# Half of the query projection moved from ahead of attention into attention, in a transformer layer on eight cores

## The chip, the cores and the metric

One Trainium2 chip, all 8 of its cores, one program on every core. The time is the device time of the slowest core in microseconds. A run is one execution; the profile is of one further execution and shows the slowest of the eight cores.

## The reference

Two sequences of 8192 tokens, width 1024, float32. One layer with attention and a mixture of experts side by side on the same normalised input:

```python
xn = _layernorm(x, axis=-1)
x = x + _L0_attn_ref(xn, Wq, Wk, Wv, Wo, bo) + _L0_ffn_ref(xn, ...)

# attention: 16 heads of 64
q, k, v = (x @ Wq), (x @ Wk), (x @ Wv)          # split into heads
scores = jnp.where(causal, q @ k.T / 8, -inf)
ctx = softmax(scores) @ v
out = ctx @ Wo + bo

# experts: 8 of inner width 512, top 2 by a sigmoid gate, and a shared one of 1024
scores = sigmoid(xf @ gate_w.T + lb_bias)
topw, topi = top_k(scores, 2)
wmean = (topw * m).sum() / max(cnt, 1)          # per expert, over all tokens that chose it
out = sum over e of where(chosen, mlp_e(xf) * wmean, 0) + mlp_shared(x)
```

## The kernel before, in words

Four cores share a sequence; each owns 2048 of its 8192 tokens (32 of every 128), so that all have the same causal work. A core makes K and V for its whole sequence (16 chunks of 512 tokens, written to memory as `k_spill` and `v_spill`), normalises, and gathers the statistics of the router for both sequences. Then come four stages, in this order on TensorE (PE, `pe_program`):

1. **Queries** (L766 to L777). 32 blocks: head pair `hp` of 8, times 4 quarters of 512 own tokens. A block is eight matmuls of 512 columns into `psK`, and ACT copies it into `q_sb` (L1067). Beside it DVE works out the routing of tokens to experts: the choices, then (L1268 to L1320) positions, `idx1`, `idx2` and `widx`. For the second half DVE needs counts that PE makes in `dispatch_counts` (L750), placed after block 24; its input `mmo` waits for 16 small transfers on SP's queue (`m1o`, `m2o`, `rs_o`, `nm_o`, L1483 to L1491).
2. **Attention** (L838 to L859). A group `q` is a head pair and a quarter of the queries; the four groups of a head pair have 9, 25, 41 and 57 units, 132 in all, 1056 over 8 head pairs. A unit is 128 keys (on the diagonal two pieces), for two heads: scores into `psS` (PE, L791), one exponential of 1024 columns on ACT into one of the buffers `pt` (L1078), on the last 9 units of a group a mask on POOL (L551), contexts into `psO` (PE, L811) and row sums into `psL` (PE, L824). PE's order is written out by a loop: scores of unit n, then for odd n the contexts of units n-3 and n-2, for even n the row sums of n-4 and n-3. The scores of unit n wait for the exponential of n-2, since there are two `psS`. ACT may run on until it needs a `pt` whose row sums aren't made (L1077).
   At a group's end DVE copies the row sums (L1340), PE spreads them over the partitions with a float32 matmul (`close`, L834, ahead of which the next group's unit 4 is summed), DVE takes the reciprocal (L1344) and writes the context (L1346). The contexts of group q+2 wait for that.
   POOL's program runs through the same groups: nine masks, then two scatters of token rows, loads that round expert weights, and at the start (L508) the output weights `wo`. SP loads K and V of the head pairs into two rings (`load_pair`, L1499), the first after the small transfers, and transposes the sorted token blocks.
3. **Output projection**, 4. **experts** and the shared one, and the sum of the results.

`wq_sb` first holds chunks of the other sequence, then the query weights, then the five `pt` and the three `xt`.

## Time and profile before

| what | value |
|---|---|
| median of 3 runs | 2179.25 us (2178.72 to 2334.89) |
| the profiled execution, its own time | 2170.89 us |
| its span, slowest of 8 cores (core 5) | 2169.0 us (others from 2158.1) |
| PE busy | 2000.3 us, 92% |
| ACT busy | 1354.5 us, 62% |
| DVE busy | 616.0 us, 28% |
| POOL busy | 291.0 us, 13% |

The busy shares are means over stages with different limits. A matmul's time in the rows is from its start to its modelled end; matmuls that follow each other overlap, so the distance between starts is what PE needs. An exponential's rows overlap likewise. The span begins with the first instruction of the core; what is outside it (1.9 us here) is launch and end.

### The profile page before, as it was taken

How to read it: one execution, taken by the hardware profiler on the slowest of the kernel's cores; microseconds unless marked ns; L12 is line 12 of the kernel's file. 1: busy time of each engine (PE TensorE's matmuls, PEld its weight loads, DVE VectorE, ACT ScalarE, POOL GpSimd, SP SyncE). 2: the span in 40 equal slices, each digit the busy share in tenths (PEclk: the TensorE clock that was granted, in tenths of full speed). 3: DMA queues.
4: the chain of work that ended last, by engine and by line, in shares of the span. 5: the costliest groups of instructions: out<-in, count | busy, mean ns of one | idle time of the engine just before them, and what ended most of it. 6: DMA issues, size and time to landing. Idle time of an engine off the chain costs nothing.

```text
span 2169.0 us, 32940 instructions; the slowest of 8 cores (2158.1 to 2169.0 us)
## 1 busy us (share of the span) xinstructions
PE 2000.3 (92%) x13792; PEld 832.7 (38%) x13792; DVE 616.0 (28%) x660; ACT 1354.5 (62%) x1587; POOL 291.0 (13%) x526
## 2 busy tenths in 40 slices
PE   5999999999999889898989999999898999999987
PEld 2444444444432222222222222222223466656533
DVE  3553443544521021212112011110202222222347
ACT  3555555555369999899998999999991011112110
POOL 2000000000012111312211020111001011111032
PEclk9999999999999999999999999999999999999999
DMA  9866666564375292754739465450105796664686
GB/s 147 180 163 153 141 163 151 134 161 125 87 187 96 74 178 50 161 112 95 144 60 173 113 146 136 127 136 12 59 1 200 225 318 237 205 213 148 198 285 243
DMA packets 144356, 322.09 MB, mean 148 GB/s; under 512 B 63888, under 2 KB 96656, under 8 KB 132240
## 3 DMA queue, kind: packets, MB, share of 16 engines
q0 software_dynamic: 22896, 126.93, 29.8%
q1 hardware_dynamic: 121312, 193.04, 28.4%
q8 instruction: 110, 1.80, 0.3%
q14 instruction: 38, 0.31, 0.1%
HBM read 315.67 MB, written 141.03 MB: 211 GB/s over the span
## 4 chain that ended last, share of the span: by engine, by line
PE 53%; ACT 26%; issue 13%; DMA 5%; DVE 2%; ACTq 0%; POOL 0%; SPq 0%; PEldq 0%; POOLq 0%; PEld 0%; DVEq 0%
ACT qw L1078 22%; PE psK L690 10%; PE psV L702 7%; PE psS L791 5%; PE psGx L899 4%; PE psD L927 4%; PE psUx L899 4%; PE psO L811 3%; PE psK L770 3%; ACT x L989 2%; PE psGx L939 2%; PE psUx L939 2%; PE psD L950 2%; PE psL L824 2%; PE psL L834 1%
## 5 line engine op out<-in xcount | busy, mean ns | idle before, releaser
L1078 ACT ACTIVATE qw<-psS 128x1024 bf16<-128x1024 f32 (+1 forms) x1056 | 965.1, 1157 | 46.9 <-PE psS L791 45.9
L791 PE MATMUL psS<-qw,kring 64*128 64x512 bf16 (+15 forms) x2560 | 416.2, 349 | 81.0 <-ACT qw L1078 79.1
L811 PE MATMUL psO<-qw,vring 128*64 128x512 bf16 (+15 forms) x2560 | 339.2, 354 | 19.5 <-DVE cw L1346 11.5
L791 PEld LDWEIGHTS psS<-qw,kring 64*128 64x128 bf16 x2560 | 106.3, 93 | 437.9 <-ACT qw L1078 393.5
L1088 ACT ACTIVATE sg<-psGx 128x512 bf16<-128x512 f32 x78 | 46.7, 598 | 353.4 <-PE psUx L899 249.1
L824 PE MATMUL psL<-qw,ones_blk 128*32 128x512 bf16 (+12 forms) x2560 | 230.9, 351 | 1.8
L690 PE MATMUL psK<-xnp,wk_sb 128*128 128x512 bf16 x1008 | 229.8, 382 | 1.7 <-ACT kev L1009 1.7
L702 PE MATMUL psV<-wv_sb,xnp 128*128 128x512 bf16 x1024 | 226.7, 379 | 1.0
L551 POOL TENSOR_TENSOR qw<-qw,msk_sb 128x128 bf16<-128x128 bf16 (+1 forms) x288 | 114.4, 400 | 821.0 <-ACT qw L1078 818.9
L1340 DVE COPY l_sb<-psL 128x512 f32<-128x512 f32 (+1 forms) x32 | 22.1, 690 | 690.8 <-PEq L856 690.8
L1009 ACT CAST kev<-psK 128x512 bf16<-128x512 f32 x128 | 74.8, 586 | 139.7 <-PE psK L690 137.2
L811 PEld LDWEIGHTS psO<-qw,vring 128*64 128x64 bf16 x2560 | 98.2, 108 | 156.5 <-issue 113.7
L1344 DVE RECIPROCAL rl_sb<-psL 128x512 f32<-128x512 f32 x32 | 107.5, 3358 | 169.2 <-PE psL L834 169.2
L702 PEld LDWEIGHTS psV<-wv_sb,xnp 128*128 128x128 bf16 x1024 | 98.9, 98 | 125.3 <-ACT vev L1018 8.7
L690 PEld LDWEIGHTS psK<-xnp,wk_sb 128*128 128x128 bf16 x1008 | 96.9, 101 | 121.4 <-ACT kev L1009 9.4
L1018 ACT CAST vev<-psV 128x512 bf16<-128x512 f32 x128 | 75.0, 586 | 94.9 <-PE psV L702 94.5
L824 PEld LDWEIGHTS psL<-qw,ones_blk 128*32 128x32 bf16 x2560 | 63.5, 93 | 137.2 <-issue 133.9
L899 PE MATMUL psGx<-xsT,qw 128*128 128x256 bf16 x736 | 91.5, 279 | 10.6 <-issue 7.4
L899 PE MATMUL psUx<-xsT,qw 128*128 128x256 bf16 x736 | 89.1, 275 | 0.0
L927 PE MATMUL psD<-qw,h 128*128 128x512 bf16 x368 | 86.0, 380 | 0.0
L899 PEld LDWEIGHTS psGx<-xsT,qw 128*128 128x128 bf16 x736 | 73.2, 100 | 25.8 <-issue 8.7
L1159 DVE TENSOR_TENSOR xnp<-xc,rs_sb 128x1024 bf16<-128x1024 f32 x64 | 78.4, 1225 | 2.2
(207 smaller groups left out, 1570.6 us busy)
## 6 DMA issues: line engine op xcount, KB each, us to landing
ys<-ysb SPq DMA_DIRECT2D x46, 512.0 KB, 6.0
qw<-x_o POOLq DMA_DIRECT2D x16, 1024.0 KB, 8.6
k_spill<-kev SPq DMA_DIRECT2D x32, 512.0 KB, 3.5
v_spill<-vev SPq DMA_DIRECT2D x32, 512.0 KB, 6.2
kring<-k_spill SPq DMA_DIRECT2D x8, 2048.0 KB, 12.2
vring<-v_spill SPq DMA_DIRECT2D x8, 2048.0 KB, 30.6
wgu_d<-wexp POOLq DMA_DIRECT2D x16, 1024.0 KB, 24.1
xch<-x_b POOLq DMA_DIRECT2D x15, 1024.0 KB, 10.5
```

The lines of the kernel that those rows point to most:

```text
L551: g.tensor_tensor(own, own, by, ALU.mult).then_inc(s_msk, 1)
L690: ins = t.matmul(psK[n % 2][:, :], wk_sb[:, dc * D + hp * 128: dc * D + hp * 128 + 128], xnp[ci % 2][:, dc * 512:(dc + 1) * 512], start=(d ...
L702: ins = t.matmul(psV[n % 2][:, :], xnp[ci % 2][:, dc * 512 + jt * 128: dc * 512 + jt * 128 + 128], wv_sb[:, dc * D + gi * 512: dc * D + gi ...
L791: ins = t.matmul(psS[n % 2][:, h * 512 + c0: h * 512 + c0 + 512 - q0], kring[rb][h * 64:h * 64 + 64, kt * 128:kt * 128 + 128], q_sb[h * 64 ...
L811: t.matmul(psO[q % 2][h * 64:h * 64 + 64, q0:512], vring[rb][:, kt * 128 + h * 64: kt * 128 + h * 64 + 64], pt[n % 5][:, h * 512 + c0: h * ...
L824: ins = t.matmul(psL[q % 2][at:at + 32, q0:512], ones_blk[:, :], pt[n % 5][:, h * 512 + c0: h * 512 + c0 + 512 - q0], start=(u == strip // ...
L899: ins = t.matmul(dst[:, half * 256:half * 256 + 256], wgu[w][:, col:col + 128], xsT[w][:, dc * 256:(dc + 1) * 256], start=(dc == 0), stop= ...
L927: ins = t.matmul(psD[hc][:, :], h_sb[w][:, ic * 256 + j * 128: ic * 256 + j * 128 + 128], wdn[w][:, ic * D + hc * 512: ic * D + hc * 512 + ...
L939: ins = t.matmul(dst[:, :], w[:, dc * 2 * IE + ic * 128: dc * 2 * IE + ic * 128 + 128], xn_own[:, dc * T + tb * 512: dc * T + tb * 512 + 512],
L1078: a.activation(bass.AP(qw, 8 * T + (n % 5) * 1024, [[QW, 128], [512, 2], [1, wide]]), bass.AP(psS[n % 2], 0, [[1024, 128], [512, 2], [1, w ...
L1159: v.tensor_tensor(xnp[ci % 2][:, p * 1024:(p + 1) * 1024].rearrange("p (c w) -> p c w", c=2), xc[p % 2].ap().rearrange("p (c w) -> p c w", ...
L1344: v.reciprocal(rl_sb[:, :], psL[q % 2][:, :]).then_inc(s_rl, 1)
```

## The change

- The query blocks ahead of attention are those of head pairs 0 to 3 (16 of 32; `QFRONT = 4`). `wq` is laid out by head pair, so its first half is all they need. The counts of the routing follow after block 14.
- The blocks of head pair hp + 1, for hp from 3 to 6, are made within attention of head pair hp, two in its group of 41 units and two in that of 57. A block is cut into four parts of two matmuls; a part stands right behind the scores of its unit (units 14, 17, 20, 23 and 27, 30, 33, 36 of the shorter group, 14, 19, 24, 29 and 34, 39, 44, 49 of the longer). They go to the bank `psX`, and DVE copies a finished block to `q_sb`. POOL loads the weights of one head pair at a time into `wq_next`.
- Row sums have one bank (`psL`); the other, `psX`, takes the spread sums of `close` and the query blocks in turn. A group's first row sum waits for DVE's copy of the group before, and the loop of row sums stops at a group's end until the next even unit.
- Seven buffers of exponentials. `xt` and the transposed blocks move into the memory of `wo`, whose loads move to POOL's group 28, behind the last transposed block.
- SP loads the first 2048 columns of K and V for head pair 0 as soon as they are stored, ahead of the small transfers, and the rest behind these; the first group waits for the former only, the second for the latter. DVE's copy `sc_row` stands ahead of the positions.

```diff
+    NPT = 7
+    QFRONT = 4
+        xt = [wo_sb[:, i * 1024:(i + 1) * 1024] for i in range(3)]
+        xst = wo_sb[:, 4 * 1024:6 * 1024]
+        pt = [wq_sb[:, i * 1024:(i + 1) * 1024] for i in range(NPT)]
+        wq_next = wq_sb[:, 7 * 1024:8 * 1024]
-        psL = [ps(m, f"psL{i}", [128, 512]) for i in range(2)]
+        psL = ps(m, "psL", [128, 512])
+        psX = ps(m, "psX", [128, 512])
...
+    def q_blocks(q):
+        hp, g = q // NQB, q % NQB
+        if not (QFRONT - 1 <= hp < 7 and g >= 2):
+            return []
+        first, step, gap = (14, 3, 13) if g == 2 else (14, 5, 20)
+        return [(hp + 1, 2 * (g - 2) + k, [first + k * gap + step * p for p in range(4)])
+                for k in range(2)]
...
# POOL
-        load_half(wo_sb, wo, 0, s_wo)
-        load_half(wo_sb, wo, 1, s_wo)
...
+            if q % NQB == NQB - 1 and QFRONT <= q // NQB + 1 < 7:
+                g.wait_ge(s_qmm, q_blocks_through(q))
+                load_query_weights(q // NQB + 2)
+            if q == NGRP - 4:
+                g.wait_ge(s_xsd, 16 * NBLK)
+                load_half(wo_sb, wo, 0, s_wo)
+                load_half(wo_sb, wo, 1, s_wo)
...
# PE
-        for n in range(8 * NCHO):
+        for n in range(QFRONT * NCHO):
...
-            if n == 6 * NCHO:
+            if n == QFRONT * NCHO - 2:
                 dispatch_counts()
...
# row_sums
+            if u == 0 and q:
+                t.wait_ge(s_lc, q)
...
# close
             t.wait_ge(s_lc, q + 1)
-            t.matmul(psL[q % 2][:, :], sel_f[0:rows, :], l_sb[0:rows, :],
+            t.wait_ge(s_rl, q)
+            t.wait_ge(s_qc, q_blocks_through(q))
+            t.matmul(psX[:, :], sel_f[0:rows, :], l_sb[0:rows, :],
...
+        def query_part(q, hp, tc, part):
+            block = (hp - QFRONT) * NCHO + tc
+            if part == 0:
+                t.wait_ge(s_wqn, 16 * (hp - QFRONT + 1))
+                t.wait_ge(s_rl, q)
+                t.wait_ge(s_qc, block)
+            for dc in (2 * part, 2 * part + 1):
+                ins = t.matmul(psX[:, :], wq_next[:, dc * 128:dc * 128 + 128],
+                               xn_own[:, dc * T + tc * 512: dc * T + tc * 512 + 512],
+                               start=(dc == 0), stop=(dc == 7))
+            if part == 3:
+                ins.then_inc(s_qmm, 1)
...
                 scores(q, u)
+                for hp, tc, beside_units in q_blocks(q):
+                    if u in beside_units:
+                        query_part(q, hp, tc, beside_units.index(u))
...
-                for m in (n - 4, n - 3):
-                    if 0 <= m < len(order):
-                        q, u = order[m]
-                        row_sums(q, u, 2 * (u % 2) if q % NQB else 0).then_inc(s_pav, 1)
-                        if u == NU[q % NQB] - 1:
-                            t.drain().then_inc(s_grp, 1)
-                        if q >= 1 and u == 4:
-                            close(q - 1)
+                while summed < min(n - 2, len(order)):
+                    q, u = order[summed]
+                    row_sums(q, u, 2 * (u % 2) if q % NQB else 0).then_inc(s_pav, 1)
+                    summed += 1
+                    if q >= 1 and u == 4:
+                        close(q - 1)
+                    if u == NU[q % NQB] - 1:
+                        t.drain().then_inc(s_grp, 1)
+                        break
...
# ACT
-                if n >= 5:
-                    a.wait_ge(s_pav, n - 4)
+                if n >= NPT:
+                    a.wait_ge(s_pav, n - NPT + 1)
...
# DVE
+            for k, (nhp, tc, _) in enumerate(q_blocks(q)):
+                v.wait_ge(s_qmm, q_blocks_through(q - 1) + k + 1)
+                v.tensor_copy(q_sb[:, nhp * T + tc * 512: nhp * T + tc * 512 + 512],
+                              psX[:, :]).then_inc(s_qc, 1)
             v.wait_ge(s_grp, q + 1)
...
# SP, ahead of the small transfers
+        load_first(0, own, s_ring_q)
         sy.wait_ge(s_ws, 1)
...
# and behind them
+        load_first(own, PFX - own, s_ring[0])
         sy.wait_ge(s_mm, 256)
-        load_pair(0)
```

On PE, at the end of the queries, before: `psK` is the query block, the three matmuls between are the counts of the routing.

```order
L770 MATMUL psK0<-xn_own,qw 128x512 [waits s_kev]
L770 MATMUL psK0<-xn_own,qw 128x512 x7
L753 MATMUL psM2<-wsum,ones_col_f 1x16 [waits s_ws]
L756 MATMUL psTt<-mmo,tri 128x128 [waits s_mmo]
L757 MATMUL psM1<-mmo,ones_mat 128x128
L770 MATMUL psK1<-xn_own,qw 128x512 [waits s_kev]
L770 MATMUL psK1<-xn_own,qw 128x512 x7
L770 MATMUL psK0<-xn_own,qw 128x512 [waits s_kev]
L770 MATMUL psK0<-xn_own,qw 128x512 x7
```

And now:

```order
L807 MATMUL psK0<-xn_own,qw 128x512 [waits s_kev]
L807 MATMUL psK0<-xn_own,qw 128x512 x7
L790 MATMUL psM2<-wsum,ones_col_f 1x16 [waits s_ws]
L793 MATMUL psTt<-mmo,tri 128x128 [waits s_mmo]
L794 MATMUL psM1<-mmo,ones_mat 128x128
L807 MATMUL psK1<-xn_own,qw 128x512 [waits s_kev]
L807 MATMUL psK1<-xn_own,qw 128x512 x7
L828 MATMUL psS0<-qw,kring0 128x512 [waits s_ring_q,s_vev,s_kev]
L828 MATMUL psS0<-qw,kring0 128x512
L828 MATMUL psS1<-qw,kring0 128x480 x2
```

Ten blocks fewer stand ahead of the counts, and one block instead of seven between them and the first scores.

On PE, in the 41-unit group of head pair 3, the scores of unit 14 (`psS0`), a row-sum slot, and the next scores, before:

```order
L791 MATMUL psS0<-qw,kring1 128x512 [waits s_exp]
L791 MATMUL psS0<-qw,kring1 128x512
L824 MATMUL psL0<-qw,ones_blk 32x512 x4
L791 MATMUL psS1<-qw,kring1 128x512 [waits s_exp]
L791 MATMUL psS1<-qw,kring1 128x512
```

And now, with the first part of a query block into `psX`:

```order
L828 MATMUL psS0<-qw,kring1 128x512 [waits s_exp]
L828 MATMUL psS0<-qw,kring1 128x512
L886 MATMUL psX<-xn_own,qw 128x512 [waits s_qc,s_rl,s_wqn]
L886 MATMUL psX<-xn_own,qw 128x512
L863 MATMUL psL<-qw,ones_blk 32x512 x4
L828 MATMUL psS1<-qw,kring1 128x512 [waits s_exp]
L828 MATMUL psS1<-qw,kring1 128x512
```

Two matmuls and a wait for three semaphores stand between the scores and the row sums; the next scores come behind both.

On POOL, from the last load of query weights to the first masks (L551) of attention, before:

```order
L433 DMA qw<-wq 128x4096 [waits s_strip]
L433 DMA cw<-wo 128x4096 [waits s_kst1,s_vst0,s_kst0,s_vst1,s_idx,s_vev]
L433 DMA cw<-wo 128x4096
L551 TENSOR_TENSOR qw<-qw,msk_sb 128x2x32 [waits s_exp,s_zero]
L551 TENSOR_TENSOR qw<-qw,msk_sb 128x2x2x32 [waits s_exp] x7
```

And now (masks at L580):

```order
L462 DMA qw<-wq 128x1024 [waits s_strip]
L580 TENSOR_TENSOR qw<-qw,msk_sb 128x2x32 [waits s_vst0,s_vst1,s_kst1,s_zero,s_kst0,s_exp,s_idx,s_vev]
L580 TENSOR_TENSOR qw<-qw,msk_sb 128x2x2x32 [waits s_exp] x7
L580 TENSOR_TENSOR qw<-qw,msk_sb 128x2x32 [waits s_exp]
L553 DMA wgu_d<-wexp 64x8192
```

The two loads of `wo` are gone from between, and the wait for the indices (`s_idx`) stands at the first mask itself.

## Rows read from the trace of the kernel before

**Rows 1.** The groups by line, whole span of the slowest core, columns as on the profile's page

```profile
L1078 ACT ACTIVATE qw<-psS 128x1024 bf16<-128x1024 f32 (+1 forms) x1056 | 965.1, 1157 | 46.9 <-PE psS L791 45.9
...
L770 PE MATMUL psK<-xn_own,qw 128*128 128x512 bf16 x256 | 55.6, 379 | 0.0
...
L1340 DVE COPY l_sb<-psL 128x512 f32<-128x512 f32 (+1 forms) x32 | 22.1, 690 | 690.8 <-PEq L856 690.8
```

**Rows 2.** The timeline of ACT in attention: start us, length us, what, [idle before <-releaser]

```profile
754.02 1.02 ACT L1078 ACTIVATE qw<-psS 128x1024 bf16<-128x1024 f32 x1 [2.19 <-PE psS L791]
...
764.43 2.07 ACT L1078 ACTIVATE qw<-psS 128x1024 bf16<-128x1024 f32 x2 [1.49 <-PE psS L791]
...
1304.78 36.49 ACT L1078 ACTIVATE qw<-psS 128x1024 bf16<-128x1024 f32 x40 [0.68 <-PE psS L791]
1341.63 52.66 ACT L1078 ACTIVATE qw<-psS 128x1024 bf16<-128x1024 f32 x58 [0.36 <-PE psS L791]
```

**Rows 3.** The timeline of all engines around a close (group of 41 to 57 units)

```profile
1339.49 0.39 PE L791 MATMUL psS<-qw,kring 64*128 64x512 bf16 x2
...
1339.81 0.40 PE L824 MATMUL psL<-qw,ones_blk 128*32 128x512 bf16 x4
...
1340.14 1.13 PE L834 MATMUL psL<-l_sb,sel_f 128*128 128x512 f32 x2
...
1341.20 0.39 PE L791 MATMUL psS<-qw,kring 64*128 64x512 bf16 x2
1341.30 3.36 DVE L1344 RECIPROCAL rl_sb<-psL 128x512 f32<-128x512 f32 x1 [4.09 <-PE psL L834]
...
1342.07 0.39 PE L791 MATMUL psS<-qw,kring 64*128 64x512 bf16 x2
...
1342.72 0.39 PE L791 MATMUL psS<-qw,kring 64*128 64x512 bf16 x2
...
1346.38 0.39 PE L791 MATMUL psS<-qw,kring 64*128 64x512 bf16 x2 [0.20 <-ACT qw L1078]
```

**Rows 4.** The timeline of all engines, last queries and first units of attention

```profile
566.48 43.33 PE L770 MATMUL psK<-xn_own,qw 128*128 128x512 bf16 x200
...
591.74 0.23 DVE L1265 TENSOR_TENSOR mmo<-m1o,m2o 128x128 bf16<-128x128 bf16 x1 [2.19 <-DMA nm_o<-nm_sb]
...
609.74 0.20 PE L753 MATMUL psM<-wsum,ones_col_f 128*1 128x16 f32 x2
...
610.19 0.29 DVE L1268 COPY nm_sb<-psTt 128x128 f32<-128x128 f32 x1 [18.21 <-PE psM L757]
...
618.29 0.17 DVE L1320 CAST widx<-ebf 128x23 uint32<-128x23 f32 x1
...
618.99 1.06 POOL L433 DMA_DIRECT2D cw<-wo  x2 [78.56 <-DVE widx L1320]
...
624.18 3.78 ACT L1078 ACTIVATE qw<-psS 128x1024 bf16<-128x1024 f32 x4
...
625.35 0.30 POOL L551 TENSOR_TENSOR qw<-qw,msk_sb 128x64 bf16<-128x64 bf16 x1 [5.30 <-ACT qw L1078]
...
626.71 1.07 PE L811 MATMUL psO<-qw,vring 128*64 128x512 bf16 x6
...
628.36 1.02 ACT L1078 ACTIVATE qw<-psS 128x1024 bf16<-128x1024 f32 x1 [0.41 <-PE psS L791]
...
629.87 1.02 ACT L1078 ACTIVATE qw<-psS 128x1024 bf16<-128x1024 f32 x1 [0.48 <-PE psS L791]
```

**Rows 5.** The timeline of SP's DMA queue, start of attention and last third

```profile
591.80 0.34 SPq L1503 DMA_DIRECT2D kring<-k_spill  x1
...
1458.94 0.32 SPq L1534 DMA_DIRECT2D xsT_d<-qw  x1
```

**Rows 6.** Windows of 2 us: length, busy PE PEld DVE ACT POOL, clock, DMA share, GB/s

```profile
604.00:606.00 2.00, 2.00 (x11) 0.91 (x10) 0.00 (x0) 0.59 (x1) 0.00 (x0) 1.00 0.67 287
...
626.00:628.00 2.00, 1.83 (x12) 0.64 (x14) 0.00 (x0) 1.95 (x3) 0.85 (x2) 0.50 0.93 225
```

More of the change, by code:

```diff
@@ L155, in build_nc @@
         vev = [sb(m, f"vev{i}", [128, 4 * 512], BF16) for i in range(2)]
+        x2 = [sb(m, f"x2{i}", [128, 4 * 512], BF16) for i in range(2)]
+        xc = [sb(m, f"xc{i}", [128, 1024], F32) for i in range(2)]
         gw_sb = sb(m, "gw_sb", [128, 8 * NE], BF16)
@@ L414, in unit0, with q_blocks_through @@
         return (q // NQB) * NUH + sum(NU[:q % NQB])
+    def q_blocks(q):
[5 more added lines that the diff above has]
+                for k in range(2)]
+    def q_blocks_through(q):
+        return sum(len(q_blocks(i)) for i in range(q + 1))
     def masked0(q, u):
@@ L435, in load_half, with load_query_weights @@
                         ).then_inc(signal, 16)
+        def load_query_weights(hp):
+            g.dma_start(out=wq_next, in_=bass.AP(wq, hp * D, [[8 * D, 128], [1, D]])
+                        ).then_inc(s_wqn, 16)
         g.dma_start(out=gw_sb[:, :], in_=gwT[:, :]).then_inc(s_gw, 16)
@@ L1063, in act_program @@
                     a.activation(sgt[:, :], lgt[:, :], AF.Sigmoid).then_inc(s_sig, 1)
-        for n in range(8 * NCHO):
+        for n in range(QFRONT * NCHO):
             hp, tc = n // NCHO, n % NCHO
@@ L1343, in dve_program @@
                 v.wait_ge(s_ctx, q)
-            v.reciprocal(rl_sb[:, :], psL[q % 2][:, :]).then_inc(s_rl, 1)
+            v.reciprocal(rl_sb[:, :], psX[:, :]).then_inc(s_rl, 1)
             v.wait_ge(s_rl, q + 1)
@@ L1508, in load_pair, with load_first @@
                          ).then_inc(s_ring[rb], 16)
+        for half in range(2):
+            sy.wait_ge(s_kst[half], 16 * NCH)
+            sy.wait_ge(s_vst[half], 16 * NCH)
+        sy.wait_ge(s_own, NCH)
+        own = 16 * 128
+        def load_first(at, width, signal):
+            for ring, spill in ((kring[0], k_spill), (vring[0], v_spill)):
+                sy.dma_start(out=ring[:, at:at + width],
+                             in_=bass.AP(spill, at, [[PFX, 128], [1, width]])
+                             ).then_inc(signal, 16)
+        load_first(0, own, s_ring_q)
+        sy.wait_ge(s_ws, 1)
+        for j in range(4):
+            for mask, dst in ((x2[0], m1o), (x2[1], m2o)):
+                sy.dma_start(out=dst[32 * j:32 * j + 32, :].rearrange("p (t e) -> p t e", e=NE),
+                             in_=bass.AP(mask, j * NE, [[2048, 32], [8 * NE, NQT], [1, NE]])
+                             ).then_inc(s_mm, 16)
+            for stat, dst in ((rs_t, rs_o), (nm_t, nm_o)):
+                sy.dma_start(out=dst[32 * j:32 * j + 32, :],
+                             in_=stat[0:32, j * NQT:(j + 1) * NQT]).then_inc(s_mm, 16)
+        load_first(own, PFX - own, s_ring[0])
         sy.wait_ge(s_mm, 256)
-        load_pair(0)
+        sy.wait_ge(s_ws, 2)
         sy.wait_ge(s_sc, 1)
```

67 lines of the change are left out of this document (33 added, 34 removed).

## The prediction

> **What bounds the kernel now.** I read the groups by line first. ACT's exponentials [rows 1] are 1056 units, 965.1 us busy with 46.9 us of idle time before them: 1012 us, attention from its first to its last unit, so ACT sets that stage. The queries before it [rows 1] are 256 matmuls on PE without idle time. ACT only copies them out, so PE sets that stage. A saving counts in full there; in attention it counts only as far as ACT's idle time changes.
>
> The timeline of ACT in attention [rows 2] comes next: runs of 40 or 58 exponentials without a break, 36.49 / 40 = 0.912 us a unit, between gaps of 0.36 to 2.19 us. So PE has room inside a run, and the question is how much. The timeline around a group's close [rows 3] tells it. PE alternates two kinds of slot: scores then row sums, and scores then two contexts. Where ACT holds nothing up, scores to scores is 1342.72 - 1342.07 = 0.65 us with row sums and 1342.07 - 1341.20 = 0.87 with contexts. Against 0.912, PE has 0.26 us to spare in the first kind and 0.04 in the second. The close puts 1341.20 - 1340.14 = 1.06 us into a slot: its next scores start at 1341.20 instead of 1339.49 + 0.91 = 1340.40, 0.80 late, and ACT idles 0.36 [rows 2]. So ACT forgives about 0.44 us of lateness.
>
> Last, the timeline of the start of attention [rows 4], for the routing chain that runs beside the queries.
>
> **The change part by part.**
>
> *Sixteen query blocks leave the stage in front of attention.* 25 blocks take 609.74 - 566.48 = 43.26 us [rows 4], 1.73 each, so 16 are **27.7 us**, all on the path. ACT's copies of them sat beside PE's work and give nothing more.
>
> *The same 128 matmuls in attention.* There are 64 parts, four head pairs of sixteen. A part is two matmuls of 512 columns, 2 x 55.6 / 256 = 0.43 us [rows 1]. To that comes what a change of kind costs PE: the next kind starts 0.32 us after the scores [rows 3], though both score matmuls (on two halves of the rows, side by side) need the 0.22 us of one; the 0.10 to 0.11 above it is the change. A part costs 0.54 us. It adds 0.28 us of lateness in a row-sum slot and 0.50 in a context slot; plain slots take off 0.26 and 0.04. In groups of 41 units the parts stand at units 14, 17, 20, 23 and 27, 30, 33, 36, kinds in turn. Stepping from 0 with ACT idling for what exceeds 0.44, the four parts in context slots give 0.06 + 0.18 + 0.06 + 0.18 = 0.48 us. In groups of 57, five units apart, four times 0.06 = 0.24. That is 0.72 a head pair, **2.9 us** over four. The lower end is 0 (no cost of the change). The upper end is the larger gap that a close left, 0.68 [rows 2], for each of the 64: 43.5 us. I take 2.9, since it comes from the row nearest in kind: twice a part's length cost 0.36.
>
> The Trainium skill speaks against this edit: TensorEngine Tiling (Array Packing), section Tiling Modes, says that changing the tiling mode, not just the tile, drains TensorE. Scores use half the rows, contexts half the columns, the new parts the whole array. The trace agrees as far as it goes: 0.32 where 0.22 would do [rows 3]. Without the drain a part would be 0.43, no slot would exceed 0.44 and this term would be 0; with it the term is the 2.9 above.
>
> *Waits added with them.* A part's first matmul waits for the last reciprocal, since both use psX. In rows 3 that reciprocal ends at 1341.30 + 3.36 = 1344.66, and the scores of unit 14 in that group start at 1346.38: 1.7 us to spare, nothing. Behind such a wait the next scores would queue, and ACT. One bank of row sums makes a group's first row sum wait for DVE's copy of the group before; that row sum now stands two units later where it stood beside the old group's last, and in the other groups it already did. Two units are 1.8 us, the copy 0.69 [rows 1]: nothing, and seven buffers cover the two units. The sixteen copies by DVE, 0.69 each, run while DVE waits for groups to end.
>
> *The start of attention.* Today the indices are ready at 618.29 + 0.17 = 618.46, POOL goes on 0.53 later, and the first mask at 625.35 waits only for its exponential [rows 4]. The counts now go to PE after 15 blocks instead of 25: 566.48 + 15 x 1.73 = 592.4. Their input is ready at 591.74 + 0.23 = 591.97, so PE just does not wait. DVE starts 0.45 later (610.19 against 609.74) and needs 8.27 us (610.19 to 618.46), some 0.2 more (an estimate, about one such short instruction) for the row copy moved ahead: 601.4. The first mask starts at 601.9 and ends at 602.2. The first exponential moves to 624.18 - 27.7 = 596.5, and the first context, 2.53 us behind it [rows 4], would come at 599.0. It waits to 602.2, and the second for its own mask, some 0.4 more. PE's later scores, so ACT, stand behind it: **3.5 us** given back. The chain is built of measured durations, so I put its lower end at 2.5. The upper end: the first transfer of K and V, 1 MB, is a quarter of the pair that was issued at 591.80 [rows 5] and was still moving 287 GB/s in 604 to 606 [rows 6], so 3.4 us of some 13.5; if the small routing transfers came later by all of that, the cost would be 6.9. A low clock also follows idle time here: 0.50, so 1.2 GHz, in 626 to 628 [rows 6], with exponentials 629.87 - 628.36 = 1.51 apart [rows 4]. I expect it for about as long as now; four more units at 0.6 us would add 2.4.
>
> *Loads.* The rest of the first pair's K and V, 3 MB, is issued at about 591 and by the rate above lands by 603, and attention's tenth unit needs it near 609: nothing. The two loads of the output weights (1.06 us on POOL [rows 4]) no longer stand ahead of the first mask, which the chain above has counted. They now stand behind POOL's masks of group 28 and wait for the sorted blocks; the last of these was issued at 1458.94 [rows 5], and that group begins 132 x 0.912 = 120 us before attention's end at 624.18 + 1012 = 1636, so at 1516: nothing queues. Three loads of query weights stand ahead of a head pair's first masks. One adds to a wait that exists (the 2.19 in rows 2, POOL late after its scatters): half of the 1.06 us that two loads took, **0.5 us**. At the other two POOL has no scatter.
>
> The sum is -27.7 + 2.9 + 3.5 + 0.5 = -20.8 us. The profiled execution took 2170.89 us (span 2169.0), so 2150.1. The median of the three runs is 2179.25, 8.4 above it, and I carry the difference over: **2158.5 us**, 0.95% less. Two per cent, about what a measurement of this kernel can tell from no change, is 43.6 us, and this is half of it.
>
> **The rivals.** *Parts do not fit, slower than before.* PE's queue is in order, so a part late by more than ACT forgives stops ACT itself. The place is the two long groups of head pairs 3 to 6. The gain is gone from (27.7 - 4.0) / 64 = 0.37 us a part; with the 0.68 of rows 2 for each it is 43.5 instead of 2.9, so 2199. For it: the contexts' slot has only 0.04 us free. Against: a close of twice the length left 0.36 and was caught up within a few slots. Chance 0.07.
>
> *Routing sets the start.* The chain's transfers lie behind the new 1 MB, PE waits for the counts ahead of the last query block, and the low clock lasts longer: 3.4 + 2.4 more, 2164. For it: the counts' input has half a microsecond in hand. Against: the small transfers are issued for 12 us after K and V have been stored, and the 1 MB can be done before. Chance 0.14.
>
> *Buffers give more than the queries.* If seven buffers let ACT run through half of its 46.9 us of idle time, 23 more, 2135. Against: the gaps of 1.49 to 2.19 [rows 2] are PE waiting at a context, with the next scores behind it in the same order; buffers of exponentials do not move scores ahead. Chance 0.03.
>
> *It does not do what it says.* The queries inside attention could cost just what they saved, through group waits on psX that I count at nothing: near 2179. Chance 0.06.
>
> **How the numbers follow.** The forecast keeps 0.70. Its own terms run from 0 + 2.5 + 0 (2154) to some 9 + 6.9 + 0.5 (2168, at 0.14 us a part). With routing and part of the third and fourth cases, 2148 to 2178 should hold it 8 times in 10. Faster by over 2% needs 2135.7 or less, the edge of the buffer case: 0.02. Slower by over 2% needs 2222.8, beyond even 0.68 a part: 0.02. Within: 0.96.
>
> **What would show it.** Right: 128 query matmuls ahead of attention, the first exponential near 596.5 us and a gap of about 3 us before the fifth; exponentials 0.91 apart through the runs with parts, and ACT idle of some 46.9 + 3.5 + 2.9 + 0.5 = 54 us in all; the part's first matmul without a wait. Wrong: ACT gaps above 0.3 us at most parts; an idle PE ahead of the counts; a wait on DVE at a group's first row sum or at a part; a wait for the rest of K and V at the tenth unit; ACT's idle total well below 46.9.

## The result, and the profile of the changed kernel

| what | before | changed |
|---|---|---|
| median | 2179.25 us | 2156.41 us (four runs, 2154.94 to 2158.97) |
| ratio, 95% interval | | 0.9902 (0.9887 to 0.9917) |
| the same kernel measured again, below | | 0.9894 (0.9862 to 0.9925) |
| profiled execution, its own time | 2170.89 us | 2154.94 us |
| its span, slowest core | 2169.0 us | 2153.1 us (core 1; others from 2138.7) |

The kernel became 1.0% faster, within the 2% of the forecast and 2 us from the 2158.5. Some runs show a lower granted clock on the cores of one die and take longer, as the 2334.89 us among the three of before; the ratios and the times of the experiments leave them out. The working behind the forecast is less good than its number: between the two profiled executions lie 15.95 us, where the sum had 20.8. The median of before lay 8.4 us above its profiled execution and I carried that over; the median of the changed kernel lies 1.5 above its own. That the two misses cancel is luck.

Exponentials can be counted along ACT's timeline, so that the same stretch is compared on all eight cores of each trace. Medians over the cores, in us ("closes" are the gaps that [rows 2] show at groups' ends):

| stretch | before | forecast | changed |
|---|---|---|---|
| ACT's first copy of queries to the first exponential | 55.77 | -27.7 | 28.15 |
| first exponential to first close (17 units) | 17.69 | +3.5 | 19.86 |
| close to close, 41-unit group of head pairs 3 to 6 | 36.83 | +0.48 | 37.51 |
| boundary of head pairs 3 and 4, from the close in the 57-unit group of the one to that in the 25-unit group of the other | 65.06 | +0.24 and +0.5 | 67.60 |
| attention, first exponential to the end of the last | 1011.06 | +6.9 | 1018.93 |

Groups by line of the changed kernel, slowest core, columns as in [rows 1]:

```profile
L1146 ACT ACTIVATE qw<-psS 128x1024 bf16<-128x1024 f32 (+1 forms) x1056 | 968.8, 1100 | 52.3 <-PE psS L828 48.4
...
L886 PE MATMUL psX<-xn_own,qw 128*128 128x512 bf16 x128 | 38.7, 384 | 0.0
...
L807 PE MATMUL psK<-xn_own,qw 128*128 128x512 bf16 x128 | 28.0, 379 | 0.0
```

Half of the query matmuls are gone from the front (L807) and stand inside (L886), without idle time ahead of them. ACT's idle time rose from 46.9 to 52.3 us, near the 54 forecast. But its busy time rose too, from 965.1 to 968.8, for the same 1056 exponentials: time is lost there that the idle column doesn't show.

The start of attention, timeline of the changed kernel (answers to [rows 4]):

```profile
567.48 26.06 PE L807 MATMUL psK<-xn_own,qw 128*128 128x512 bf16 x120
592.93 0.23 DVE L1333 TENSOR_TENSOR mmo<-m1o,m2o 128x128 bf16<-128x128 bf16 x1 [2.36 <-DMA nm_o<-nm_sb]
593.47 0.20 PE L790 MATMUL psM<-wsum,ones_col_f 128*1 128x16 f32 x2
...
597.55 3.77 ACT L1146 ACTIVATE qw<-psS 128x1024 bf16<-128x1024 f32 x4
602.02 0.17 DVE L1390 CAST widx<-ebf 128x23 uint32<-128x23 f32 x1
602.33 1.46 POOL L580 TENSOR_TENSOR qw<-qw,msk_sb 128x64 bf16<-128x64 bf16 x4 [60.90 <-DVE widx L1390]
602.78 1.06 PE L848 MATMUL psO<-qw,vring 128*64 128x512 bf16 x6 [2.63 <-POOL qw L580]
604.43 1.02 ACT L1146 ACTIVATE qw<-psS 128x1024 bf16<-128x1024 f32 x1 [3.10 <-PE psS L828]
```

The queries began 1.0 us later on this core than on that of [rows 4]; with that taken off, each step stands within 0.6 us of the forecast: first exponential 596.6 for 596.5, mask 601.3 for 601.9, first context 601.8 for 602.2, and a gap of 3.10 us for about 3 before the fifth exponential.

ACT in the long groups of head pairs 5 (with parts) and 7 (without), against [rows 2]:

```profile
1284.98 37.16 ACT L1146 ACTIVATE qw<-psS 128x1024 bf16<-128x1024 f32 x40 [0.68 <-PE psS L828]
1322.50 53.30 ACT L1146 ACTIVATE qw<-psS 128x1024 bf16<-128x1024 f32 x58 [0.36 <-PE psS L828]
...
1537.19 36.47 ACT L1146 ACTIVATE qw<-psS 128x1024 bf16<-128x1024 f32 x40 [0.68 <-PE psS L828]
```

The gaps between the runs are the old ones. The runs themselves are longer: 37.16 against 36.47 for 40 exponentials, 53.30 against 52.66 [rows 2] for 58, with no break in them. One looks in vain for idle time; the exponentials stand a little further apart. PE around a part, once in a slot with contexts and once in one with row sums (head pair 3):

```profile
1068.98 0.39 PE L828 MATMUL psS<-qw,kring 64*128 64x512 bf16 x2 [0.20 <-ACT qw L1146]
1069.31 0.61 PE L886 MATMUL psX<-xn_own,qw 128*128 128x512 bf16 x2
1069.84 0.62 PE L848 MATMUL psO<-qw,vring 128*64 128x512 bf16 x4
1070.40 0.39 PE L828 MATMUL psS<-qw,kring 64*128 64x512 bf16 x2
...
1073.74 0.39 PE L828 MATMUL psS<-qw,kring 64*128 64x512 bf16 x2
1074.06 0.60 PE L886 MATMUL psX<-xn_own,qw 128*128 128x512 bf16 x2
1074.60 0.40 PE L863 MATMUL psL<-qw,ones_blk 128*32 128x512 bf16 x4
1074.93 0.39 PE L828 MATMUL psS<-qw,kring 64*128 64x512 bf16 x2
```

The exponentials beside them, picked singly from ACT's timeline; the first two belong to the first part, the others to the second:

```profile
1069.68 1.09 ACT L1146 ACTIVATE qw<-psS 128x1024 bf16<-128x1024 f32 x1
1070.83 1.02 ACT L1146 ACTIVATE qw<-psS 128x1024 bf16<-128x1024 f32 x1
...
1074.46 1.06 ACT L1146 ACTIVATE qw<-psS 128x1024 bf16<-128x1024 f32 x1
1075.37 1.07 ACT L1146 ACTIVATE qw<-psS 128x1024 bf16<-128x1024 f32 x1
```

The pace of an unbroken run is 0.905 us from start to start ((52.61 - 1.02) / 57 in the run of 58 without parts below, taking the last row's length off). Behind the part in the context slot it is 1.15, 0.24 more; behind the other 0.91, nothing. A gap of 0.06 between two rows (1069.68 + 1.09 to 1070.83) is all that one would see.

### The profile page after: what moved, and what is told of

Read it like the earlier page. It is cut to its first block, busy times and chain, and to the rows that moved or that the text cites. A ratio compares the mean times of both kernels' runs of the same rounds, so it can differ in the third digit from the quotient of the medians.

```text
span 2153.1 us, 32992 instructions; the slowest of 8 cores (2138.7 to 2153.1 us)
## 1 busy us (share of the span) xinstructions
PE 1995.4 (93%) x13792; PEld 825.7 (38%) x13792; DVE 626.8 (29%) x676; ACT 1348.3 (63%) x1571; POOL 292.1 (14%) x529
## 4 chain that ended last, share of the span: by engine, by line
PE 59%; ACT 23%; issue 8%; DMA 7%; DVE 3%; POOL 0%; SPq 0%; ACTq 0%; PEldq 0%; POOLq 0%; PEld 0%; DVEq 0%
ACT qw L1146 19%; PE psK L727 10%; PE psS L828 8%; PE psV L739 6%; PE psO L848 6%; PE psGx L967 4%; PE psD L995 4%; PE psUx L967 4%; PE psL L863 3%; ACT x L1057 2%; PE psGx L1007 2%; PE psUx L1007 2%; PE psD L1018 2%; PE psX L875 2%; DMA xch<-x_b 1%
## 5 line engine op out<-in xcount | busy, mean ns | idle before, releaser
L1146 ACT ACTIVATE qw<-psS 128x1024 bf16<-128x1024 f32 (+1 forms) x1056 | 968.8, 1100 | 52.3 <-PE psS L828 48.4
L848 PE MATMUL psO<-qw,vring 128*64 128x512 bf16 (+15 forms) x2560 | 338.1, 354 | 16.6 <-DVE cw L1418 11.5
L580 POOL TENSOR_TENSOR qw<-qw,msk_sb 128x128 bf16<-128x128 bf16 (+1 forms) x288 | 114.4, 400 | 879.3 <-ACT qw L1146 816.3
L1416 DVE RECIPROCAL rl_sb<-psX 128x512 f32<-128x512 f32 x32 | 107.4, 3358 | 162.7 <-PE psX L875 162.7
```

Of the source, the lines that this page charges most:

```text
L580: g.tensor_tensor(own, own, by, ALU.mult).then_inc(s_msk, 1)
L848: t.matmul(psO[q % 2][h * 64:h * 64 + 64, q0:512], vring[rb][:, kt * 128 + h * 64: kt * 128 + h * 64 + 64], pt[n % NPT][:, h * 512 + c0: h ...
L1146: a.activation(bass.AP(qw, 8 * T + (n % NPT) * 1024, [[QW, 128], [512, 2], [1, wide]]), bass.AP(psS[n % 2], 0, [[1024, 128], [512, 2], [1, ...
L1416: v.reciprocal(rl_sb[:, :], psX[:, :]).then_inc(s_rl, 1)
```

## The experiments

Each edit is to the changed kernel, where nothing else is said. Where only stretches are compared there is one run. The long groups agree within 0.05 us on most cores; the start scatters between cores by up to 1.3 us and a boundary by up to 5, and attention's length with them.

**Parts left out.**

```diff
     def q_blocks(q):
-        if not (QFRONT - 1 <= hp < 7 and g >= 2):
-            return []
+        return []
...
-            qcol = (q // NQB) * T + g * 512
+            qcol = (q // NQB) % QFRONT * T + g * 512
```

> Left out: the query blocks of heads 8 to 15; these heads use the queries of heads 0 to 7, so the output is not the reference's. The loads of the query weights stay. In the changed kernel the 40 exponentials between the two closes of a 41-unit group take 37.51 us in head pairs 3 to 6 (36.83 in the pairs without parts), and the stretch of a 57-unit group with the nine units behind it 63.6 to 65.0 (before: 63.05 to 64.5). Theory A, the parts alone cost this, 0.69 and 0.53 us a group: 36.83 and 63.05 to 64.5 in all of them, attention shorter by 4 x 1.22 = 4.9 us. Rival, the one bank of row sums or the waits on psX cost it: the 41-unit groups of head pairs 3 to 6 stay above 37.2, attention shorter by under 2 us. The boundary from head pair 3 to 4 is alike under both, since the load of weights stays.

Measured: 36.83 us at the 41-unit groups of head pairs 3 to 6, 62.92 or 64.40 at the boundaries of head pairs 4 to 7, attention 1013.28 (median of the cores) against 1018.93: 5.65 less. The parts alone cost what the long groups lost. Run by run it is 0.69 or 0.70 a group (36.46 against 37.16, 52.61 against 53.30), eight groups, 5.5 us. One bank and the waits of `close` on psX cost nothing here; the boundaries of head pairs 4 to 7 are even 0.1 shorter than before. DVE's copies are left out with the parts; the next run has them, and its 57-unit groups are as short. The boundary of head pairs 3 and 4 stays long (66.77 to 70.40).

**Parts in row-sum slots only, and in context slots only.**

```diff
-        first, step, gap = (14, 3, 13) if g == 2 else (14, 5, 20)
-        return [(hp + 1, 2 * (g - 2) + k, [first + k * gap + step * p for p in range(4)])
-                for k in range(2)]
# row sums
+        units = [14, 18, 22, 26, 30, 34, 36, 38] if g == 2 else [15, 19, 23, 27, 31, 35, 39, 43]
# contexts
+        units = [15, 19, 23, 27, 31, 35, 37, 39] if g == 2 else [14, 18, 22, 26, 30, 34, 38, 42]
+        return [(hp + 1, 2 * (g - 2) + k, units[4 * k:4 * k + 4]) for k in range(2)]
```

> All parts stand in slots with row sums, four units apart (the last three of the 41-unit group two apart). Theory A, ACT forgives 0.27 us of lateness and no more: a part makes the next scores 0.28 late in such a slot and 0.50 in one with contexts, so only the latter cost, some 0.24 each. Then the 41-unit groups with parts take 36.83 to 37.1 instead of 37.51, and the 57-unit ones give back their 0.53; attention shorter by 3.2 to 4.9 us. Rival B, a part costs the same in either kind of slot, through the change of kind on PE: 37.51 stays, attention unchanged within 0.5.

> All parts stand in slots with contexts. Theory A: eight times 0.24 in a group instead of four, less the 0.28 that the group's end gives back: 1.64 instead of 0.69 and 0.53, so 38.4 to 38.6 between the closes of a 41-unit group, and attention longer by some 4 x 2.0 = 8 us. Rival B, the kind of slot doesn't matter: 37.51 stays, attention unchanged within 0.5. The recorded step (ACT forgives 0.44): 0.06 a part in either arrangement of widely spaced parts, so 37.3 and attention shorter by 1 to 2.

ACT's timeline, head pair 5, core 0, without parts, with all in row-sum slots, with all in context slots:

```profile
1276.97 36.46 ACT L1145 ACTIVATE qw<-psS 128x1024 bf16<-128x1024 f32 x40 [0.68 <-PE psS L827]
1313.80 52.61 ACT L1145 ACTIVATE qw<-psS 128x1024 bf16<-128x1024 f32 x58 [0.36 <-PE psS L827]
```

```profile
1277.39 36.91 ACT L1145 ACTIVATE qw<-psS 128x1024 bf16<-128x1024 f32 x40 [0.68 <-PE psS L827]
1314.66 52.61 ACT L1145 ACTIVATE qw<-psS 128x1024 bf16<-128x1024 f32 x58 [0.36 <-PE psS L827]
```

```profile
1282.60 37.94 ACT L1145 ACTIVATE qw<-psS 128x1024 bf16<-128x1024 f32 x40 [0.68 <-PE psS L827]
1320.89 53.97 ACT L1145 ACTIVATE qw<-psS 128x1024 bf16<-128x1024 f32 x58 [0.36 <-PE psS L827]
```

The same eight parts cost nothing, 0.70 (as changed) or 1.36 in the 57-unit group, by the slot alone. In row-sum slots of the 41-unit group they cost 0.45; there three stand two units apart, and by the sizes of the prediction two of them meet a slot that is still 0.24 late. Theory A's direction holds and the same price in either slot does not; its sizes were 0.1 to 0.2 off (37.27 from close to close against 36.83 to 37.1 expected, 38.30 against 38.4 to 38.6; most of the parts in context slots cost 0.21, with starts 1.11 apart). Attention is 3.2 us shorter with row-sum slots and 6.3 longer with context slots (1015.7 and 1025.2 against 1018.9); 3.2 to 4.9 and some 8 were expected.

**The wait for the indices, from ahead of the first mask to ahead of the first scatter.**

```diff
         g.wait_ge(s_vev, 8 * NCH)
-        g.wait_ge(s_idx, 3)
...
         def scatter(tt):
+            if tt == 0:
+                g.wait_ge(s_idx, 3)
```

> POOL's wait for the routing indices moves from ahead of the first mask to ahead of the first scatter. Theory: the gap of 3.1 us before the fifth exponential is the first context waiting for that mask, behind the indices; it goes to some 0.4 us, and the stretch from the first exponential of attention to the first one behind the first close (17 exponentials) goes from 19.5 to 20.4 us back to the 16.7 to 18.0 of the kernel before, attention shorter by 2 to 3 us. Rival 1, the context waits for the counts and the row copy on DVE or for K and V: the gap stays. Rival 2, the stretch of low clock that followed the idle time gets longer without the stop: less than 1 us is won.

Measured: 16.69 to 17.95 us to the first close, median 16.78 against 19.86. ACT's timeline at the start, core 1:

```profile
597.65 4.74 ACT L1147 ACTIVATE qw<-psS 128x1024 bf16<-128x1024 f32 x5
```

The gap before the fifth exponential is gone: the wait for the indices is the whole of it. Attention as a whole became only 1.2 us shorter (1017.8 against 1018.9), not 2 to 3; the first boundary alone took 67.6 us here and 66.4 in the changed kernel, within what boundaries scatter.

**The changed kernel again.**

> The changed kernel once more, beside the kernel before on the same chip, as the measure for the next two. Both theories: 2153 to 2160 us, 0.7 to 1.1% below the kernel before; in attention 37.51 us for the 41-unit groups with parts, 19.5 to 20.4 from the first exponential to the first close, 67.4 to 67.7 at most cores for the boundary from head pair 3 to 4.

Measured: 2151.97 us (2151.14 to 2155.50), just under the 2153 to 2160 expected, with the second ratio of the table above. The stretches came again: 37.52 us, 19.61 to 20.72, and 67.56 to 67.66 at seven cores (69.60 at one).

**All queries in front again.** The rest of the change stays; `QFRONT = 8`, both halves of the weights loaded ahead, the counts behind block 24.

> Undoes one part of the change: all 32 query blocks stand ahead of attention again, the rest (one bank of row sums, seven buffers, K and V sooner, the output weights later) stays. Theory: the move of the queries is all that pays and all that costs. First exponential 55.8 us after the first copy of queries instead of 28.15; the 41-unit groups 36.83, the boundary of head pairs 3 and 4 back to 65 to 66, the stretch to the first close 16.7 to 18; the time within 4 us of the kernel before. Rival, the buffers and the bank give or cost something of their own: more than 5 us off the kernel before, with attention shorter or longer than its 1005 to 1012 us by as much.

Measured: 2177.3 and 2177.6 us, beside 2170.5 to 2180.7 of the kernel before. First exponential 55.77 behind the first copy, 16.77 to the first close, 36.83 in the 41-unit groups, attention 1012.5. Buffers, bank and earlier loads have no gain of their own that these runs can tell.

**Three edits together.** Parts in row-sum slots, the indices' wait at the first scatter, and POOL's other work of a head pair's last group behind the next group's masks:

```diff
+            if q % NQB == NQB - 1 and q < NGRP - 1:
+                continue
+            for p in ([q - 1, q] if q and q % NQB == 0 else [q]):
+                if 2 <= p < NQT + 2:
+                    scatter(p - 2)
...
```

> Three edits to the changed kernel: parts only in row-sum slots (as in e2), the wait for the indices at the first scatter (as in e4), and POOL's scatters, weight rounds and query-weight loads of a head pair's last group postponed to behind the masks of the next group of nine units. Theory: the boundaries of the first five head pairs are long (65 to 70 us against 62.9 to 64.4 later) because nine masks queue behind that work on POOL; postponed, all of them come to 62.9 to 64.5, some 2 to 4 us less for each of four or five. With 2.9 from the start and 2 to 3 from the slots: attention at 1000 to 1006 us instead of 1015 to 1021, and a time of 2136 to 2146. Rival, POOL is not what holds these boundaries (the one bank, the scatters' traffic): they stay at 65 to 69, and the time is 2148 to 2153.

Measured: 2137.98 us (2134.78 to 2148.12), ratio 0.9826 (0.9791 to 0.9860); attention 1000.9. The boundaries of all head pairs are 62.92 to 64.40 (one 65.66), those of the first four had been 64.9 to 69.6. The first two edits, each alone above, left these at 64.9 to 70.0, so it is the third: POOL's queue is what made them long.

**The load of the query weights alone, one group later.**

```diff
-            if q % NQB == NQB - 1 and QFRONT <= q // NQB + 1 < 7:
+            if q % NQB == 0 and QFRONT <= q // NQB < 7:
                 g.wait_ge(s_qmm, q_blocks_through(q))
-                load_query_weights(q // NQB + 2)
+                load_query_weights(q // NQB + 1)
```

> Only the load of a head pair's query weights moves: from ahead of that head pair's first masks to behind the masks of its first group. Theory: its 0.6 us on POOL stands behind two scatters and a weight round at the boundary from head pair 3 to 4 and makes the first masks late there; that stretch goes from 67.4 to 67.7 to 65.6 to 66 at most cores (65.06 of the kernel before and 0.5 for the parts), attention shorter by some 2 us. Rival, the stretch is long for its parts or for the first wait on query weights: it stays at 67.4 to 67.7. At the next two boundaries, without scatters, both expect nothing.

A miss. The boundary takes 67.11 to 69.84 us, not 65.6 to 66. In the changed kernel POOL's timeline there reads (slowest core):

```profile
1110.08 1.06 POOL L547 DMA_INDIRECT xs<-cw,idx  x1 [0.17 <-issue]
...
1113.46 0.58 POOL L462 DMA_DIRECT2D qw<-wq  x1
...
1114.03 1.49 POOL L580 TENSOR_TENSOR qw<-qw,msk_sb 128x64 bf16<-128x64 bf16 x4
...
1116.13 1.02 ACT L1146 ACTIVATE qw<-psS 128x1024 bf16<-128x1024 f32 x1 [1.62 <-PE psS L828]
```

The load stands in the way as thought: on core 4 the gap ahead of the head pair's first exponentials is 2.55 us in the changed kernel and 1.78 without the load. PE's wait for the first mask is 0.56 of these 0.77 us (2.52 against 1.96), the length of the load; behind it PE's scores run at the low clock already. But the gap is the smaller part of the price. Core 4 of this run, and core 4 of the kernel with all queries in front, which has the same gap; timeline and windows of 2 us (columns as in [rows 6]):

```profile
1106.42 1.02 ACT L1146 ACTIVATE qw<-psS 128x1024 bf16<-128x1024 f32 x1 [1.78 <-PE psS L828]
...
1109.22 1.02 ACT L1146 ACTIVATE qw<-psS 128x1024 bf16<-128x1024 f32 x1 [0.51 <-PE psS L828]
```

```profile
1104.00:1106.00 2.00, 0.76 (x8) 0.33 (x9) 0.00 (x0) 0.65 (x1) 1.99 (x6) 1.00 0.70 246
...
1108.00:1110.00 2.00, 2.00 (x20) 0.66 (x16) 0.00 (x0) 1.49 (x2) 0.42 (x1) 0.50 0.95 406
```

```profile
1139.15 4.26 ACT L1143 ACTIVATE qw<-psS 128x1024 bf16<-128x1024 f32 x5 [1.79 <-PE psS L825]
```

```profile
1140.00:1142.00 2.00, 2.00 (x30) 0.95 (x32) 0.00 (x0) 2.00 (x4) 0.85 (x2) 1.00 0.86 285
```

Behind the one gap the granted clock fell to 0.50, so 1.2 GHz, and exponentials came 1.3 to 1.5 us apart; behind the other it stayed at 1.00. The stretches differ by 69.82 - 64.95 = 4.9 us, of which the parts are 0.7. Directly behind this boundary's gap the clock fell on two of eight cores before the change, on all eight with it and in this run, on six without parts, on four with all queries in front. Why so often with the change is open: the load isn't the cause by itself, since the clock fell on all eight cores without it too, and no run here tells the rest apart.

**Five buffers instead of seven** (`NPT = 5`).

> The changed kernel with five buffers of exponentials instead of seven. Theory: the loop of row sums stops at a group's end, so where a group's last unit is the first of a row-sum slot (groups of 9 and 41 units) the next group's first row sum stands two units later; five buffers make ACT wait there for some 0.3 us, seven cover it. So the last units of the 41-unit groups and the 9-unit groups get longer by 0.2 to 0.4 each, attention by 2 to 6 us, the other stretches stay (24.31 to the second close, 36.83 only where nothing is added). Rival, the buffers carry nothing: all stretches stay within 0.1. Other rival, one bank needs them: over 1 us at each of 32 groups, attention longer by 20 or more.

Another miss: 36.89 and 37.57 where it had been 36.83 and 37.51, and attention isn't longer (1016.5 against 1018.9, within what the boundaries scatter). A close costs 0.06 us more, and the boundary of head pairs 4 and 5, where it is shortest, 0.15 (63.75 against 63.60); 0.2 to 0.4 us a group and 2 to 6 in all were expected. The two more buffers are worth next to nothing.

**The first K and V behind the small transfers** (the call `load_first(0, own, s_ring_q)` moves down, ahead of the rest).

> Undoes one part of the change: the first 2048 columns of K and V for head pair 0 are loaded behind the small transfers again, still ahead of the rest. Theory: without the early load attention would wait: issued near 591.8 and moving some 265 GB/s, the first 1 MB lands near 597 to 599, so the first exponential comes 1.5 to 4 us later than 28.15 us after the first copy of queries; the first mask waits for the indices until 602 anyway, so the stretch to the first close gets shorter by the same amount, and the net loss is under 1.5 us. The small transfers, in front of everything now, end no sooner (their issue from 579.8 to 591.8 sets them). Rival, the early 1 MB delays the small transfers: the counts on PE and the indices come 1 us or more sooner here. Other rival, K and V come much later, behind 4 MB in all: the first exponential is 8 us or more later.

The first exponential comes 28.98 to 33.24 us after the first copy, the first close sooner by up to 2.8; together 1.0 us later in the mean of the cores, two of them 2.4. Expected were 1.5 to 4 us for the exponential, where 0.8 to 5.1 came, and under 1.5 in all; single cores lie outside both. The small transfers end as they did: DVE's step on their data starts 22.7 to 23.3 us after the first copy, and 22.9 to 23.6 in the changed kernel. So the early load is needed, for about 1 us.

**Four edits.** The kernel with three, and the last group's row sums of a head pair spread sooner:

```diff
-                    if q >= 1 and u == 4:
+                    if q >= 1 and u == (1 if q % NQB == 0 else 4):
                         close(q - 1)
```

> The kernel of e7 and one edit more: PE spreads the row sums of a head pair's last group behind unit 1 of the next group instead of unit 4. In all kernels so far some 1.5 us of ACT idle stand at the second group of each head pair, since its first context waits for the writing of that group's result, behind the reciprocal. Theory: 3 to 4 units sooner takes this wait away: the stretch from the third close of one head pair to the first of the next goes from 62.9 to 64.4 (57-unit groups with the nine units behind) to 61.4 to 63.0, 1.3 to 1.5 us at each of seven, attention at 990 to 993 us instead of 1001, and a time of 2124 to 2134. Rival, the wait only moves into the nine-unit group (copy, spread and reciprocal now stand among its diagonal units, where PE has no room): the stretch stays within 0.5, the time at 2135 to 2140.

Better than expected: 2112.9 to 2119.3 us in five runs, ratio **0.9728** (0.9712 to 0.9745). Attention takes 979.8 us, and every boundary on every core 61.04 to 61.09: 1.9 us or more below the kernel with three edits, mostly 3.3, where 1.3 to 1.5 were expected. ACT's timeline behind the boundary of head pairs 3 and 4, for the kernel with three edits (core 2) and the one with four (core 0):

```profile
1103.15 2.85 ACT L1149 ACTIVATE qw<-psS 128x1024 bf16<-128x1024 f32 x3 [1.02 <-PE psS L831]
1107.50 1.94 ACT L1149 ACTIVATE qw<-psS 128x1024 bf16<-128x1024 f32 x2 [1.49 <-PE psS L831]
1109.76 1.02 ACT L1149 ACTIVATE qw<-psS 128x1024 bf16<-128x1024 f32 x1 [0.33 <-PE psS L831]
```

```profile
1087.66 10.83 ACT L1149 ACTIVATE qw<-psS 128x1024 bf16<-128x1024 f32 x12 [0.59 <-PE psS L831]
1098.75 23.63 ACT L1149 ACTIVATE qw<-psS 128x1024 bf16<-128x1024 f32 x26 [0.26 <-PE psS L831]
```

Windows of 2 us of the first, same core:

```profile
1106.00:1108.00 2.00, 1.16 (x8) 0.43 (x8) 1.54 (x3) 0.51 (x2) 1.10 (x3) 1.00 1.07 295
1108.00:1110.00 2.00, 2.00 (x12) 0.42 (x12) 0.44 (x1) 1.67 (x3) 1.70 (x3) 0.51 0.97 229
```

The wait of 1.49 for the written context is gone, and with it the shorter gaps behind it, which were PE at a granted clock of 0.51; with four edits it is 1.00 throughout this stretch on all cores. That second part is what the expectation lacked.

**The four edits with all queries in front.**

> The kernel of e11 with all 32 query blocks ahead of attention again, so what the move of the queries is worth where attention has no other stops. Theory A, a block inside costs only what its parts cost in row-sum slots: 27.6 us come back in front, attention loses the 0.44 us of each of four 41-unit groups, 1.8 in all, and nothing at the 57-unit ones or at the head pairs' boundaries (61.05 stays): attention at 977 to 979 us, and a time 25 to 27 us above that of e11, 2141 to 2145. Rival, what surrounds the move cost more than its parts also here (weights, waits on psX, the low clock after gaps): attention shorter by 4 us or more, and the difference under 23 us.

Measured: 2138.69 to 2144.58 us in four runs, ratio 0.9840 (0.9813 to 0.9868), so 24.9 us above the kernel with four edits by the medians of these runs (2141.5 and 2116.6), at the lower edge of the 25 to 27 expected. Attention 977.8 against 979.8: what the queries cost inside is down to 2.0 us, of which 1.8 are the four 41-unit groups. By the stretches the move is worth 25.6 us here (27.6 less 2.0), and was worth 20.5 to 21.2 in the changed kernel (27.6 less the 6.4 or 7.1 by which attention was longer than with all queries in front: 1018.9 and, measured again, 1019.6 against 1012.5). The whole times don't show this difference: there the two runs with all queries in front lie 25.5 us above the changed kernel measured beside them.

## Why the prediction was right or wrong

*Sixteen blocks, -27.7.* Right: 55.77 - 28.15 = 27.62 on every core.

*The parts, +2.9.* Too small by half; they cost 5.5, and the step that failed is "So ACT forgives about 0.44 us of lateness". The part itself is 0.53 to 0.54 as worked out (1069.84 - 1069.31 and 1074.60 - 1074.06). Its lateness, 0.50 and 0.28 by slot, is right too. But I set the close's 0.80 against the idle gap of 0.36 in [rows 2], and that gap begins where the previous exponential's row ends, 1.09 us after its start, while in a run the next one starts after 0.905. From start to start the close cost more:

```profile
1340.18 1.09 ACT L1078 ACTIVATE qw<-psS 128x1024 bf16<-128x1024 f32 x1
1341.63 1.02 ACT L1078 ACTIVATE qw<-psS 128x1024 bf16<-128x1024 f32 x1 [0.36 <-PE psS L791]
```

1.45 - 0.905 = 0.54 (kernel before). So ACT forgives 0.26. With that a part in a context slot costs 0.50 - 0.26 = 0.24, what the rows above show, and four a group are 0.96. The end of the 41-unit group gives back 0.26: its last exponential, of half width, lets the next start after 0.64 us (1314.04 and 1314.68 on core 1) where it took 0.90 without parts. That leaves the 0.70. The two experiments on the slots show the threshold from both sides: 0.28 us late costs nothing, 0.50 costs 0.21 or more. By the rule of the Trainium skill that I weighed (TensorEngine Tiling (Array Packing), section Tiling Modes) the trace agrees: 0.11 of the 0.54 is more than two matmuls need.

*Waits added with the parts, 0.* Right. The groups by line show no idle time ahead of L886, and without the parts the long groups are back at 36.83.

*The start, +3.5.* The mechanism and the chain were right; the price was 2.2 (median of the cores, 1.5 between the two profiled cores). On the two profiled cores the low clock lasted about as long as before, as I expected (0.50 from 626 to 632, now from 600 to 604 and 0.52 to 606), but now it began before the wait for the mask was over, so that fewer units ran in it: behind the fifth exponential ACT's gaps were 0.48, 0.52, 0.38 before and 0.48 alone on the slowest core now. Windows of 2 us (columns as in [rows 6]), before and changed:

```profile
632.00:634.00 2.00, 2.00 (x26) 0.81 (x22) 0.00 (x0) 1.62 (x3) 0.51 (x2) 0.86 1.01 258
```

```profile
600.00:602.00 2.00, 0.15 (x4) 0.00 (x0) 1.80 (x13) 1.33 (x2) 0.00 (x0) 0.50 0.87 264
...
606.00:608.00 2.00, 2.00 (x30) 0.93 (x28) 0.00 (x0) 2.00 (x3) 0.47 (x2) 1.00 1.03 369
```

*The query weights, +0.5.* The load's own wait is 0.56, as forecast, but the boundary grew by 2.5, of which the parts are 0.7. What I left out is that a gap can be followed by the low clock, at 1.4 us or more each time (before, the boundary of head pairs 1 and 2 took 65.1 us on the three cores where the clock stayed at 1.00 and 66.4 to 66.5 on the five where it fell to 0.50). This is the second step that failed, and it also names what I did not look for: the long boundaries, which the kernel had before, were worth more than all the terms of the sum but the first: 11 us by the kernel with three edits, 32 by the one with four, each with the gains of the parts and the start taken off.

*Loads, 0.* Right: no wait at the tenth unit, and the early K and V are worth 1 us.

*The carry from profile to median, +8.4.* Wrong (the changed kernel's median lies 1.5 above its profile), and it hid a sum that was 4.8 us short. Between the two profiled cores the queries began 1.0 later, attention took 9.0 more instead of 6.9 (1012.06 and 1021.05), and what follows attention 1.7 more (532.8 and 534.5, where the cores of before differ from 529.2 to 535.3). Inside attention the parts cost 2.6 more than forecast and the start 1.3 to 2.0 less; 2.8 more lie in the 25-unit groups of this one core, which on six of the eight kept their 22.5, for a reason that no run here shows.

*What would show it.* Two of these signs misled. "Exponentials 0.91 apart through the runs with parts" was broken, yet "ACT gaps above 0.3 us at most parts" did not appear, and the idle total came out as forecast: a loss of 0.24 that hides in the overlap of two rows is in neither.

*The rivals.* Parts that do not fit is what happened in part, at 0.09 us a part instead of 0.37. Routing set the start through the chain that the forecast has; what the rival adds did not come: the input of the counts was ready 0.2 us later at most (592.93 less the 1.0, against 591.74), PE did not wait for it, and fewer units ran at the low clock, not more. The buffers give next to nothing by the run with five, and waits on psX at groups cost nothing by the run without parts.

## What to carry to other kernels

Take the slack of an engine from start to start in an unbroken run, not from the idle column, which counts from the end of rows that overlap. Put inserted work into the slots that have room: the same 64 parts cost 11, 5.5 or 1.8 us by their place. And at the seams of a loop look at who stands in the queue ahead of the first short task: here POOL's scatters ahead of masks and a late spread of row sums, with the low clock behind the gaps they left, held some 32 us (attention 1018.9 - 979.8 = 39.1, less 3.7 for the parts and 3.1 for the start).

## What was not expected of the hardware

It seems that PE can run out of instructions. In head pair 5 one core of the changed kernel stood still for 5.16 us ahead of a context whose data were all there; the profile calls it issue. Timeline, and one of the DMA queues in the microsecond 1299 to 1300 (packets, MB, share of the 16 engines' time), core 3:

```profile
1302.28 1.06 PE L848 MATMUL psO<-qw,vring 128*64 128x512 bf16 x4 [5.16 <-issue]
...
1303.93 2.12 ACT L1146 ACTIVATE qw<-psS 128x1024 bf16<-128x1024 f32 x2 [5.96 <-PE psS L828]
```

```profile
q8 instruction: 1, 0.02, 5.8%
```

A packet of instructions moved there, the first since 1274, and PE went on 2.3 us behind it. A DMA transpose was still under way, issued behind 4 MB of K and V; its row on SP's queue lasted 38.94 us where most last about 2, and its data landed 59.8 us after it began:

```profile
1243.98 38.94 SPq L1612 DMA_TRANSPOSE cw<-xs  x1
```

In the same group (41 units) PE stopped for 3.0 to 16.6 us on one or two cores in six other runs, all of them with parts in attention; in one it was 14.44 us on the slowest core (the weights one group later, 2162.77 us). In each of these stops such a packet moved, and PE went on 2.2 to 4.8 us behind it. In the four kernels without parts, the one before among them, no core stopped there. The Trainium skill (Runtime: NRT & Kernel Launch, section Instruction fetch mechanics) says that each engine refills its instruction memory through a DMA queue of its own and that the cost of crossing a block is mostly hidden; here it was not, with a DMA share of 1.98 in 1285 to 1290, where core 2, which did not stop, had 0.63.

The granted clock does not follow from a gap's length alone: behind gaps of 1.78 and 1.79 us it fell in one kernel and stayed in another. In the kernel with four edits, without gaps over 0.7 us at the boundaries, it stayed at 1.00 there on all cores.
